# Layer 2 attention: scores multiplied a second time in transposed form, in place of turning the probabilities

### Which function is being tuned?

```python
scores = jnp.einsum('bhqd,bhkd->bhqk', q, k_h) / math.sqrt(HEAD_DIM)          # HEAD_DIM = 16, 512 x 512 for each head
causal = jnp.triu(jnp.ones((t, t), dtype=bool), k=1)
scores = jnp.where(causal[None, None], jnp.finfo(scores.dtype).min, scores)
attn = jax.nn.softmax(scores, axis=-1)
ctx = jnp.einsum('bhqk,bhkd->bhqd', attn, v_h)
ctx = ctx.transpose(0, 2, 1, 3).reshape(b, t, D_OUT)
return ctx @ Wo
```

### What was edited?

The scores' multiply and the row maxima stay, but VectorE's sum with the mask now goes to a scratch tile that nobody reads. GpSimd splits the negated maxima of two heads into high and low parts, TensorE turns them into rows, and ScalarE copies four rows under the stacked queries; rows of ones (for the head's own version) stand under the stacked keys. A second multiply (`cross`), with contraction 100, then gives scores minus maximum with the keys on the output's partitions. ScalarE takes the exps straight from PSUM in three instructions (512, 512, 256 columns) into what `apply` reads, and GpSimd clears the masked triangles of the four diagonal blocks with two selects. The ten turnings and the three copies of a slot are gone. There are three stacks instead of two, eight probability buffers instead of six, scores run four slots ahead, `apply` comes in three parts, and GpSimd's weight work lies in other slots.

```diff
 SCORES_AT = {3: (0, 0), 2: (1, 0), 0: (1, 3 * P), 1: (2, 0)}
-PROBS_AT = {3: 0, 2: SEQ, 0: SEQ + 3 * P, 1: 2 * SEQ}
 ROW_TILES = (3, 2, 0, 1)
 PIECES = 3
 
 
-TURNED_AT = {0: (0, 0), 1: (1, 0), 3: (1, 3 * P), 2: (2, 0)}
-TURNED_WIDTH = (SEQ, SEQ, 2 * P)
-KEY_TILES = (0, 1, 3, 2)
+CROSS_AT = {0: (0, 0), 1: (1, 0), 3: (1, 3 * P), 2: (2, 0)}
+CROSS_WIDTH = (SEQ, SEQ, 2 * P)
+CROSS_KEYS = ((0,), (1, 3), (2,))
 HEAD_PROBS = 2 * SEQ + 2 * P
 
 
-STACK_DMAS = 16 * (2 * PARTS + 2 * PARTS)
-RING = 6
+STACKS = 3
+SHIFT_ROWS = 4
+SHIFT_COLS = SEQ_TILES * SHIFT_ROWS + P
+HALF_STACK = 16 * 2 * PARTS
+FIRST_PT, RING = 6, 8
 VALUE_COLS = HD1 + 2
 HEAD_ROWS = P // GROUP1
-APPLY_KEYS = ((0, 3), (1, 2))
-
-
-SIDE_SLOT = 44
-AHEAD_SCORES, AHEAD_MAXIMA, AHEAD_EXPS = 3, 2, 1
+APPLY_KEYS = ((0,), (1,), (3, 2))
+APPLIED = len(APPLY_KEYS)
+
+
+AHEAD_SCORES = 4
+PAIRS1 = SLOTS1 // 2
...
-OUT_SLOTS = (2, 3, 4, 5, 10, 11, 12, 13)
+OUT_SLOTS = (3, 5, 7, 9, 17, 19, 21, 23)
+SIDE_SLOTS = (41, 43, 45, 47)
+RAISE_SLOTS = (49, 51, 53, 55)
...
-        q_stack = sb("q_stack", [P, 2, 2, SEQ], F32R)
-        k_stack = sb("k_stack", [P, 2, 2, SEQ], F32R)
+        stack_bytes = 4 * 2 * SEQ
+        q_stacks, k_stacks = ([over(f"{n}_stack{r}", [P, 2, SEQ], stack_at + (2 * i + r) * stack_bytes, F32R)
+                               for r in range(2)] for i, n in enumerate("qk"))
+        sb("stacks_place", [P, 4, 2, SEQ])
...
-        probs = sb("probs", [P, GROUP1, HEAD_PROBS])
-
-        pT = over("pT", [P, RING, HEAD_PROBS], xT_at)
+        last_stack_at = aligned(nc.sbuf_base)
+        q_stacks.append(over("q_stack2", [P, 2, SEQ], last_stack_at, F32R))
+        k_stacks.append(over("k_stack2", [P, 2, SEQ], last_stack_at + stack_bytes, F32R))
+        sb("last_stack_place", [P, 2, 2, SEQ])
+        last_pT = sb("last_pT", [P, RING - FIRST_PT, HEAD_PROBS])
+
+        first_pT = over("pT", [P, FIRST_PT, HEAD_PROBS], xT_at)
...
-        neg_max = sb("neg_max", [P, GROUP1, SEQ_TILES])
+        neg_max = sb("neg_max", [P, 2, SEQ_TILES, 2])
+        shift_cols = sb("shift_cols", [P, 2, SHIFT_COLS], F32R)
...
+        masked = over("masked", [P, HEAD_PROBS], low_at)
...
+            for u in range(STACKS):
+                load_stacks(u)
+            for u in range(STACKS, UNITS1):
                 if u == KV1:
                     sp.wait_ge(part_lo, TURNS_OF[1])
-                sp.wait_ge(scored, PIECES * GROUP1 * (u - 1))
+                sp.wait_ge(crossed, PIECES * GROUP1 * (u - STACKS + 1))
                 load_stacks(u)
-                if u == 3:
+                if u == 5:
...
-            def exps(s):
-                h = s % GROUP1
-                for qt in ROW_TILES:
-                    act.wait_ge(max_done, SEQ_TILES * s + maxima_before(qt))
-                    act.activation(row_probs(s, qt), row_probs(s, qt), ACT.Exp, bias=neg_max[:, h, qt:qt + 1],
-                                   scale=-1.0).then_inc(exp_done, 1)
-
-            def copy_turned(s):
-                if s >= RING:
-                    act.wait_ge(applied, 2 * ((s - RING) // GROUP1 + 1))
-                for piece in (1, 2):
-                    width, at = TURNED_WIDTH[piece], piece * SEQ
-                    act.wait_ge(pT_ready, PIECES * s + piece + 1)
-                    act.activation(pT[:, s % RING, at:at + width], ps_t[piece][:, 0:width], ACT.Copy).then_inc(pT_act, 1)
+            def ones_rows(r, version):
+
+                act.wait_ge(pads_set, 1)
+                rows_at = slice(STACK, STACK + SHIFT_ROWS)
+                act.activation(k_stacks[r][rows_at, version, :],
+                               ident[rows_at, STACK + version:STACK + version + 1].broadcast_to([SHIFT_ROWS, SEQ]),
+                               ACT.Identity, bias=ident[rows_at, STACK + 2 + version:STACK + 3 + version]).then_inc(ones_set, 1)
+
+            def max_rows(j):
+
+                act.wait_ge(max_turned, j + 1)
+                act.activation(q_stacks[j // 2 % STACKS][STACK:STACK + SHIFT_ROWS, j % 2, :], max_bank(j)[0:SHIFT_ROWS, :],
+                               ACT.Copy).then_inc(max_in, 1)
+
+            def exps(s, pieces):
+                if s >= RING and pieces[0] == 0:
+                    act.wait_ge(applied, APPLIED * ((s - RING) // GROUP1 + 1))
+                for piece in pieces:
+                    width, at = CROSS_WIDTH[piece], piece * SEQ
+                    act.wait_ge(crossed, PIECES * s + piece + 1)
+                    act.activation(head_probs(s)[:, at:at + width], ps_t[piece][:, 0:width], ACT.Exp,
+                                   scale=SCALE1).then_inc(exp_done, 1)
 
             for tile in range(TILES - 1):
                 if tile < 2:
                 copy_values(tile)
                 for j in PARTS_AFTER[tile]:
                     high_part(j)
-                if tile == SEQ_TILES + 1:
-                    act.wait_ge(v_done, SEQ_TILES)
-                if tile == TILES - 2:
-                    exps(0)
-            for s in range(SLOTS1 + 2):
-                u, h = divmod(s, GROUP1)
-                if s + AHEAD_EXPS < SLOTS1:
-                    exps(s + AHEAD_EXPS)
-                if s < SLOTS1:
-                    copy_turned(s)
+                if tile < STACKS:
+                    for version in range(2):
+                        ones_rows(tile, version)
+            max_rows(0)
+            for s in range(SLOTS1):
+                exps(s, (0,))
+                if s % 2 == 1 and (s + 1) // 2 < PAIRS1:
+                    max_rows((s + 1) // 2)
+                exps(s, (1, 2))
                 if s == 0:
                     copy_values(TILES - 1)
-                    act.wait_ge(v_done, TILES)
                 if s in PARTS_IN_LOOP:
                     high_part(PARTS_IN_LOOP[s])
 
...
-            pool.memset(k_stack[:, :, :, :].bitcast(F32), 0.0).then_inc(pads_set, 1)
+            for r in range(2):
+                pool.memset(k_stacks[r][:, :, :].bitcast(F32), 0.0)
+            pool.memset(k_stacks[2][:, :, :].bitcast(F32), 0.0).then_inc(pads_set, 1)
             pool.memset(v_flat[:, :], 1.0).then_inc(pads_set, 1)
+            pool.memset(shift_cols[:, :, :].bitcast(F32), 0.0).then_inc(shift_set, 1)
...
+            def split_maxima(j):
+
+                pool.wait_ge(max_done, SEQ_TILES * (2 * j + 2))
+                if j == 0:
+                    pool.wait_ge(shift_set, 1)
+                if j >= 2:
+                    pool.wait_ge(max_turned, j - 1)
+                both = shift_cols[:, j % 2, 0:SEQ_TILES * SHIFT_ROWS].rearrange("p (t c) -> p t c", c=SHIFT_ROWS)
+                hi, lo = both[:, :, 0:2], both[:, :, 2:4]
+                pool.tensor_copy(hi, neg_max[:, j % 2, :, :]).then_inc(max_split, 1)
+                pool.wait_ge(max_split, 2 * j + 1)
+                pool.tensor_tensor(lo, neg_max[:, j % 2, :, :], hi.bitcast(F32), ALU.subtract).then_inc(max_split, 1)
+
+            def clear_masked(s):
+
+                pool.wait_ge(exp_done, PIECES * (s + 1))
+                at = head_probs(s)
+                three_tiles = at.rearrange("p (b c) -> p b c", c=P)[:, 0:9:4, :]
+                pool.affine_select(three_tiles, three_tiles, [[0, 3], [1, P]], ALU.is_ge, fill, base=0,
+                                   channel_multiplier=-1).then_inc(cleared, 1)
+                one = at[:, SEQ + 3 * P:2 * SEQ]
+                pool.affine_select(one, one, [[1, P]], ALU.is_ge, fill, base=0, channel_multiplier=-1).then_inc(cleared, 1)
+
+            split_maxima(0)
             turn_rows(TILES - 1)
-            for s in range(2, SLOTS1):
-                pool.wait_ge(pT_dve, s)
+            fill = pool.to_reg(0.0)
+            for s in range(SLOTS1):
+                if s >= 1:
+                    clear_masked(s - 1)
+                if s % 2 == 0 and s // 2 + 1 < PAIRS1:
+                    split_maxima(s // 2 + 1)
                 if s in OUT_SLOTS:
                     out_weight(OUT_SLOTS.index(s))
-                if SIDE_SLOT <= s < SIDE_SLOT + KC:
-                    side_weight(s - SIDE_SLOT)
-                if SIDE_SLOT + KC <= s < SIDE_SLOT + 2 * KC:
-                    raise_diagonal(s - SIDE_SLOT - KC)
+                if s in SIDE_SLOTS:
+                    side_weight(SIDE_SLOTS.index(s))
+                if s in RAISE_SLOTS:
+                    raise_diagonal(RAISE_SLOTS.index(s))
+            clear_masked(SLOTS1 - 1)
...
             def maxima(s):
 
-                if s >= GROUP1:
-                    dve.wait_ge(pT_ready, PIECES * (s - GROUP1 + 1))
+                j, version = divmod(s, 2)
+                if version == 0 and j >= 2:
+                    dve.wait_ge(max_split, 2 * (j - 1))
                 for qt in ROW_TILES:
                     bank, at = SCORES_AT[qt]
                     seen = (qt + 1) * P
                     dve.wait_ge(scored, PIECES * s + bank + 1)
-                    dve.tensor_tensor_reduce(row_probs(s, qt), ps_s[bank][:, at:at + seen], mask[:, SEQ - seen:SEQ],
```

(166 more changed lines are left out.)

### What did one profiled run look like?

One profiled execution on the slowest core, in us unless ns is written; L12 is line 12 of the kernel. 1 busy time (PEld: TensorE's weight loads), 2 busy tenths in 40 slices (PEclk: granted clock), 3 DMA queues, 4 the chain that ended last, 5 costly groups with the idle time before them and its releaser, 6 DMA issues. The chain is left out here.

```text
span 1175.2 us, 20479 instructions
## 1 busy us (share of the span) xinstructions
PE 1135.8 (97%) x6634; PEld 952.6 (81%) x6634; DVE 780.6 (66%) x2463; ACT 705.3 (60%) x1646; POOL 410.5 (35%) x342
## 2 busy tenths in 40 slices
PE   7899999999999999999999999999999899999997
PEld 6788888788888888888888778888888677777786
DVE  6866776667776667766677762223336899999775
ACT  6656665556665566666566544543112899999524
POOL 4654554255444445534443513334013210020200
PEclk9999999999999999999999999999999999999999
DMA  6011110111110100110100012222001223321001
GB/s 230 19 40 43 37 32 24 30 28 37 53 29 21 37 32 24 55 27 11 45 19 28 1 37 75 68 78 76 1 18 24 57 70 80 98 53 33 2 1 72
DMA packets 30364, 51.24 MB, mean 44 GB/s; under 512 B 5680, under 2 KB 6576, under 8 KB 30256
## 3 DMA queue, kind: packets, MB, share of 16 engines
q1 hardware_dynamic: 29680, 48.85, 14.7%
q10 hardware_dynamic: 576, 1.05, 0.2%
HBM read 38.35 MB, written 2.10 MB: 34 GB/s over the span
## 5 line engine op out<-in xcount | busy, mean ns | idle before, releaser
L487 POOL TENSOR_TENSOR turned<-turned,sin 128x512 f32<-128x512 f32 x73 | 94.4, 1293 | 310.3 <-ACT turned L347 310.3
L363 ACT ACTIVATE probs<-probs,neg_max 128x256 f32<-128x256 f32 (+1 forms) x256 | 119.8, 473 | 11.3 <-DVE neg_max L580 11.3
L1477 ACT ACTIVATE a_probs<-a_probs,a_neg_max 128x512 f32<-128x512 f32 (+3 forms) x256 | 122.6, 562 | 0.1
L1661 DVE CUSTOM_DVE_ANT_0 a_probs<-bank,a_mask 128x512 f32<-128x512 f32 (+3 forms) x256 | 109.8, 486 | 6.2 <-PE bank L1881 6.1
L490 POOL TENSOR_TENSOR turned<-turned,by_cos 128x512 f32<-128x512 f32 x73 | 101.1, 1385 | 5.7
L96 PE MATMUL bank<-wo_hi,oT_hi 128*128 128x512 f32 x256 | 100.3, 392 | 1.7 <-DVE oT_lo L643 1.7
L734 PE MATMUL bank<-xT_hi,wq_hi 128*128 128x512 f32 x256 | 101.7, 397 | 0.0
L734 PE MATMUL bank<-xT_lo,wq_hi 128*128 128x512 f32 x256 | 100.3, 392 | 0.0
L734 PE MATMUL bank<-xT_hi,wq_lo 128*128 128x512 f32 x256 | 100.0, 391 | 0.0
L96 PE MATMUL bank<-wo_hi,oT_lo 128*128 128x512 f32 x256 | 99.9, 390 | 0.0
L96 PE MATMUL bank<-wo_lo,oT_hi 128*128 128x512 f32 x256 | 99.7, 389 | 0.0
(11 more groups left out here) (234 smaller groups left out, 3155.1 us busy)
## 6 DMA issues: line engine op xcount, KB each, us to landing
staged<-weights SPq DMA_DIRECT2D x70, 256.0 KB, 2.7
f_staged<-weights_f SPq DMA_DIRECT2D x33, 256.0 KB, 2.7
a_q_stack<-a_qT_hi SPq DMA_DIRECT2D x64, 64.0 KB, 2.0
rows<-x_rows SPq DMA_DIRECT2D x2, 1024.0 KB, 7.4
a_k_stack<-a_kT_hi SPq DMA_DIRECT2D x64, 32.0 KB, 2.0
a_q_stack<-a_qT_lo SPq DMA_DIRECT2D x32, 64.0 KB, 2.0
out<-rows SPq DMA_DIRECT2D x8, 256.0 KB, 2.0
a_raw<-weights_qkv SPq DMA_DIRECT2D x4, 384.0 KB, 4.4
```

Source lines behind the costliest of these rows:

```text
L363: act.activation(probs[:, s % 2, h, 0:width], probs[:, s % 2, h, 0:width], ACT.Exp, bias=neg_max[:, s % 2, h:h + 1], scale=SCALE0, accum_o ...
L487: pool.tensor_tensor(at, at, sin[:, :], ALU.mult).then_inc(sin_done, 1)
L1477: act.activation(row_probs(s, qt), row_probs(s, qt), ACT.Exp, bias=neg_max[:, h, qt:qt + 1], scale=-1.0).then_inc(exp_done, 1)
L1661: dve.tensor_tensor_reduce(row_probs(s, qt), ps_s[bank][:, at:at + seen], mask[:, SEQ - seen:SEQ], -SCALE1, HIGHEST, ALU.add, ALU.min, neg ...
```

### How fast was the old version?

| what | value |
| --- | --- |
| median of 3 timed runs | 1178.39 us (1176.61 to 1178.45) |
| span of the profiled execution | 1175.2 us |
| busy over the span: PE, DVE, ACT, POOL | 97%, 66%, 60%, 35% |
| loop of the second attention (first turning to last) | 912.4 to 1091.2 us |
| busy in 980 to 1000 us, of 20.00: PE, DVE, ACT, POOL | 19.38, 18.92, 19.21, 0.00 us |
| granted TensorE clock there | 1.00 |
| four maxima of a slot on VectorE, start to end (1001.04 to 1002.76) | 1.72 us |
| four exps of a slot on ScalarE (timeline, at 1005.48) | 1.92 us |
| a slot in the first four (starts 916.80, 920.74, 924.62, 928.50) | 3.9 us |
| GpSimd addition of 128x128 in this loop | 457 ns |

### What did the forecast say?

The prediction took TensorE to stay the bound: a unit falls from 11.03 to 9.4 us, saving 1.6 x 16 = 26 us, and the longer way to the first cross gives back 1 or 2, for 1154 us, range 1142 to 1168.

### Did it help?

Run time went down by 1.6%.

The kernel after takes 1158.62 us (median of 4 runs, 1157.12 to 1160.07) against 1177.56 us for the kernel before in the same comparison: 18.9 us less, a ratio of 0.984 with a 95% interval of 0.9826 to 0.9854. The profiled execution has a span of 1155.6 us. The first cross multiply starts at 914.1 us, where the first turning started at 912.4; the last starts at 1072.4, where the last turning started at 1091.2.

A forecast was written before the change was run, and what follows sets the result against it.

The forecast's parts named there:

- the ten turnings give way to a cheaper multiply on the bounding engine: On TensorE, in each slot, ten turnings of about 1.16 to 1.28 us give way to four matmuls of 0.64 us.
- short detour: In the loop before, the chain of waits leaves TensorE for VectorE's copy once a unit, within the unit's 11.03 us.
- The price of the unit after: TensorE's work for a unit of four slots: 5.12 + 2.44 + 1.32 = 8.9 us, with waits 9.4 us.
- VectorE and ScalarE with slack: VectorE needs some 2.1 us and ScalarE under 2.0 us a slot, while TensorE stays the bound at 2.2 us.
- The later start: The longer way to the first cross (maxima of two heads, split, turn, copy) gives back 1 or 2 us.
- The strongest way to the other side: Slow selects, splits and semaphore trips make GpSimd's slot 3.0 us, the loop grows, 1194 us; slower by over 0.2% 0.08.
- The forecast's own estimate: GpSimd's 512 columns of select a slot, at its addition's 457 ns for 128 columns, plus splits stay under 2.2 us.

### Why was the prediction right, and where its sum was off?

**The outcome.** The forecast was faster, 1154 us with a range of 1142 to 1168; measured were 1158.62 us, 18.9 us less than before. The main cause: TensorE, VectorE and ScalarE all stood near their limits in the loop of the second attention (19.38, 18.92 and 19.21 us busy of 20), the change takes work from all three, and TensorE then sets the pace almost alone (20.00 us busy of 20, VectorE 16.07, ScalarE 13.78), at 9.84 us for a unit of four heads where 11.03 us had passed. That is 1.19 us for each of 16 units, 19.0 us.

**What each relief is worth.** With VectorE's copy of turned probabilities cut to 32 columns and nothing else changed, a unit of the kernel before took 10.47 us, all but 0.25 of it TensorE's, and the kernel 1169.28 us against 1178.22. With four multiplies in place of the ten turnings and nothing else changed, a unit took 10.34 us, with ScalarE busy throughout, and the kernel 1172.19. With both, ScalarE still held it at 10.22 us and the kernel at 1169.92. Only the whole change, which also takes ScalarE's two copies away and leaves it three exps, gets below 10 us. In the other direction, one copy of 512 columns put back on VectorE in the kernel after made a unit 10.51 us and the kernel 1171.72, with TensorE's work as it was. Relieving ScalarE alone was not tried, nor were the third stack, the two more probability buffers and the longer lead of the scores without the rest of the change.

**That the ten turnings give way to a cheaper multiply on the bounding engine: right.** The unit that TensorE sets fell from the 10.47 us just told to 9.84; both hold a wait of a quarter of a microsecond, so its own work fell by the same 0.63, from about 10.2 to about 9.6. It is not the whole gain of 1.19 us. The other 0.56 is the wait for VectorE that the chain had once a unit, which the prediction named as a short detour and folded into the unit's 11.03.

**The price of the unit after: mis-sized.** The prediction added 8.9 us of TensorE work and allowed 0.5 us of waits, 9.4 in all, and took eight sets of four multiplies at 0.64 us each. The 0.64 came from a set of scores that stood behind transposes. Three of the four cross sets stand behind apply and took 0.84 us there, 0.60 us a unit more. That price stood in the trace of the kernel before, where a set of scores follows apply (line 1881 is the scores):

```profile
964.12 0.84 PE bank L1881 x4
```

Apply, now in three parts, took 2.57 us instead of 2.44. The waits were smaller than allowed, 0.26 us for one cross in a unit that comes before ScalarE's exps are done. 8.88 + 0.60 + 0.13 + 0.26 = 9.87, the measured 9.84 but for rounding. The 0.44 us a unit above the forecast make 7.0 us, while the time was missed by 4.6. From first to last start the loop is 20.5 us shorter (158.3 against 178.8), 1.5 more than 16 units at 1.19, so part of the difference lies in the loop's first and last slots; the rest was not followed.

That the 0.20 us belong to the handover and not to the multiply shows in the kernel with each cross doubled: the set behind apply grew by 0.64, not by 0.84. There the set's first weight load started 0.08 us before the end of apply, where that of a set behind transposes started 0.27 us before their end.

The Trainium skill, TensorEngine Tiling (Array Packing), section Tiling Modes, states that changing the tiling mode drains the TensorEngine. The trace agrees as far as it goes: apply runs in 128x32 tiles and the cross over the full width, and 0.84 against 0.64 us and the late weight load are seen at that place; that the drain is their cause was not tried, for no run left apply untiled.

**VectorE and ScalarE with slack: right.** Some 2.1 us a slot were forecast for VectorE and under 2.0 for ScalarE. Of 20 us they are busy 16.07 and 13.78, so in a slot of 2.46 us 1.98 and 1.69. An exp of 512 columns from PSUM took 597 ns, as the copy from PSUM had at 594.

**The later start: right.** One to two us were forecast for the longer way to the first cross; it starts 1.7 us later than the first turning had, 914.1 against 912.4.

**The strongest way to the other side, GpSimd as the bound at 3.0 us a slot: it did not come.** A select of 384 columns took 520 ns and one of 128 columns 292, together 0.81 us a slot. The forecast's own estimate was too dear as well: an addition of two tiles takes 457 ns for 128 columns, the select of one tile 292.

### What carries over to other kernels?

When several engines are over 90% busy in a loop, a change pays in full only if it relieves all of them: take each engine's own time for a turn of the loop, set the new values side by side, and the largest is the least that a turn can take; waits between the engines come on top. The change here cut all three. Of its 18.9 us, TensorE's relief alone brought 6.0, VectorE's alone 8.9 and both together 8.3. By the pace of the unit these were 0.69, 0.56 and 0.81 of 1.19 us; in the two kernels with less work on TensorE the clock fell at both ends of the loop, and they gained less than their units say. Price a group of matmuls from a row where the same kind of work stands ahead of it: behind a column-tiled apply four multiplies took 0.84 us, and 0.64 behind untiled work where nothing was waited for.

### What did the runs show of the hardware that was not expected?

The clock fell in the first slots of the loop, more in some kernels than in others, and with TensorE or TensorE and VectorE relieved it fell again near the loop's end. Windows of four microseconds with four multiplies in place of ten turnings, and nothing else changed (stretch, its length, then busy time of PE, PEld, DVE, ACT and POOL with their counts, granted clock, share of the DMA engines, GB/s):

```profile
912.00:916.00 4.00, 2.56 (x16) 1.93 (x14) 3.73 (x17) 2.30 (x7) 1.65 (x2) 1.00 0.36 84
916.00:920.00 4.00, 2.56 (x13) 1.94 (x12) 2.99 (x11) 3.11 (x7) 0.04 (x1) 0.73 0.18 42
920.00:924.00 4.00, 3.16 (x12) 2.60 (x11) 2.26 (x7) 2.48 (x7) 1.12 (x2) 0.50 0.35 81
...
932.00:936.00 4.00, 4.00 (x28) 2.31 (x24) 1.42 (x8) 2.20 (x6) 1.12 (x2) 0.64 0.00 0
...
1060.00:1064.00 4.00, 3.63 (x29) 2.17 (x28) 4.00 (x18) 4.00 (x10) 0.00 (x0) 1.00 0.32 74
1064.00:1068.00 4.00, 3.69 (x16) 3.33 (x15) 3.66 (x13) 3.40 (x9) 0.00 (x0) 0.58 0.27 62
```

TensorE was busy 2.56 of 4 us in each of the first two windows; in the second the clock fell, and TensorE was then granted 0.50, the 1.2 GHz level, for 12 us and more; a set of four multiplies took 1.52 us there and 0.86 at full clock. The kernel before, with 3.02 and 2.85 us busy in the same two windows, kept 1.00. So taking work from TensorE in a stage that waits for others can cost clock: this kernel gained 6.0 us where its unit time of 10.34 us promised 11, with some 2.8 of the missing five lost at the start. But its second fall, which cost 2.5 us, came after windows in which TensorE was busy 3.71 and 3.63 of 4 us, more than in the kernel before where it kept 1.00 at the loop's start; what brought it on stays open. The kernel after has one such dip, 2.78 us busy in 920 to 924 and then a clock of 0.58 in 924 to 928, and the kernel with each cross multiply doubled has none (3.46 us busy in 920 to 924). The Trainium skill, TensorE: Matmul & The Clock Gate, Part 1, says that activity of TensorE releases its throttle and idleness brings it back. The windows at the loop's start agree in direction, for the falls there followed windows of little work (2.56 us busy of 4 here, 2.78 in the kernel after); the fall at 1064 us does not show it.

An exp of 512 columns from SBUF to SBUF had taken 728 ns in this loop before the change, and an exp of as many from PSUM takes 597 (the one from SBUF had a column as its bias, so source and bias were changed together).
